# Expert down weights and biases kept on chip, output bias added by VectorE, 23 and 39 expert tiles

## Chip, core and metric

The kernel runs on one core of one Trainium2 chip. The metric is the device time of one execution in microseconds (us); lower is better.
## What is computed

Two transformer layers on x (2048 x 256), each a cross attention to 1601 rows and then a mixture of 8 experts, all in float32. The change lies in the experts:

```python
# layer 0: the best expert of 8 for each row, hidden size 1024, gated
h = x @ w1[e]                      # 256 x 2048
a, g = jnp.split(h, 2, axis=1)
y = jax.nn.silu(a) * g @ w2[e]     # 1024 x 256, kept where e is the row's best, times max_prob
# layer 1: the best two of 8, with biases, and a shared expert
h = jax.nn.gelu(flat @ W1[e] + b1[e], approximate=False)
out = out + combine[:, e:e + 1] * (h @ W2[e] + b2[e])
```

## The kernel before

The phases follow each other with a barrier between them: `project`, `attention0`, `route`, `experts` for layer 0, then `project`, `attention1`, `route`, `experts`, `combine` for layer 1.

`route` (L1295) norms the rows, multiplies them with the router's weights, finds the best one or two experts of each row, and counts. Every expert gets a whole number of tiles of 128 rows. VectorE works out each row's place in the sorted order (`b.slot`) and the expert of every tile (`b.texp`, L1514). GpSimd then scatters the rows to `sorted_in` in HBM with 16 (layer 0) or 32 (layer 1) indirect transfers (L1414), and the barrier waits for them. SP issues the routing's own small loads at the start of the phase and has nothing after them.

`experts` (L1520) runs over T tiles. T comes from `routing`: 16 row tiles (32 in layer 1) plus 7, rounded up to an even number, so 24 and 40. Rows and weights are double-buffered. For each tile t:

- GpSimd copies the tile's expert number into one of four cells (`name`, L1551), when the up product of tile t-2 is done.
- SP (`load_up`, L1577 and L1578; `load_down`, L1585 to L1588) loads the tile's rows, reads the number into a register (`value_load`, L1570), and loads that expert's up weights w1 (2 MB in layer 0, 1 MB in layer 1) and its down weights w2 (1 MB), in layer 1 its two biases too. It stores the finished tile of three tiles back (L1594).
- TensorE transposes the rows (`turn`, L1625), multiplies with w1 (`rise`, L1635: 64 matmul passes in layer 0 and 32 in layer 1), and multiplies the activated result with w2 (`fall`, L1657: 16 passes of 256 columns). In layer 1 two more passes with one row of ones add the output bias (L1660). The order is written out: up product of t+1, transposes of t+2, down product of t.
- VectorE copies the transposed rows out (L1715), in layer 0 multiplies the gate in (L1720), and copies the down product out (L1728). ScalarE does Silu (L1692) or Gelu with the up bias (L1701).

All engines run this as loops over two or four tiles, with semaphore counts computed in registers. `combine` gathers each row's expert outputs and ends the layer.

Of the kernel before, what the change touches and what calls it, by code (L numbers as in the profile page):

```python
# [59 lines left out]
def routing(top):  # L60

    na = NT * top
    nt = na + E - 1
    return na, nt + nt % 2
# [727 lines left out]
def attention0(nc, b, io):  # L792
# [51 lines left out]
    with nc.Block() as block:  # L844
# [13 lines left out]
        def _(sp):  # L858
            def clear_sorted():

                sp.wait_ge(zero, 1)
                n = 0
                for xs in b.xs:
                    flat = xs.rearrange("(p a) d -> p (a d)", p=P)
                    for at in range(0, xs.shape[0] // P * D, DC * QC):
                        sp.dma_start(flat[:, at:at + DC * QC], zeros).then_inc(b.cleared, 16)
                        n += 1
                return n
# [424 lines left out]

def route(nc, b, io, l):  # L1295
# [31 lines left out]
    expd = b.carve([P, NT, E])  # L1327
    n = f"r{l}_"
    s = norm_sems(b, n)
    loaded, turned, copied, kept, prod, evac, chain, onehots, counted, shifted, exped, placed, sent, act_done = (  # L1330
        b.sem(n + x) for x in ("loaded", "turned", "copied", "kept", "prod", "evac", "chain", "onehots",
                               "counted", "shifted", "exped", "placed", "sent", "act_done"))
    NL = 7 if l else 5
    with nc.Block() as block:
        @block.sync
        def _(sp):
# [8 lines left out]
            else:  # L1345
                sp.dma_start(shared_w, io["shared_w"].rearrange("(c p) n -> p c n", p=P)).then_inc(loaded, 16)
                sp.dma_start(shared_b, io["shared_b"].rearrange("(a n) -> a n", a=1).to_broadcast([P, D])
                             ).then_inc(loaded, 16)
            sp.wait_ge(loaded, 16 * (4 + (TC if l == 0 else 2)))
# [69 lines left out]
        def _(dve):  # L1419
# [94 lines left out]
            link(dve.tensor_scalar(b.texp[:, 0:T], owner_f[:, :], float(E - 1), None, ALU.min))  # L1514
            dve.wait_ge(placed, 1)
            if l == 1:
                dve.wait_ge(act_done, 1)

def experts(nc, b, io, l):  # L1520

    _, T = routing(l + 1)
    W = HID * (2 - l)
    NOW = 4
    assert T % NOW == 0
    b.used = b.expert_at
    w1 = [b.carve([P, DC, W]) for _ in range(2)]
    w2 = [b.carve([P, MC, D]) for _ in range(2)]
    b1 = [b.carve([P, MC]) for _ in range(2)]
    b2 = [b.carve([1, D]) for _ in range(2)]  # L1530
    xt = [b.carve([P, D]) for _ in range(2)]
    xT = [b.carve([P, DC, P]) for _ in range(2)]
    gated = [b.carve([P, HID]) for _ in range(2)]
    h = [b.carve([P, MC, P]) for _ in range(2)]
    y = [b.carve([P, D]) for _ in range(2)]
    now = b.carve([1, NOW], u32)
    n = f"e{l}_"
    named, turned, turned_out, up, active, hidden, down, y_out = (
        b.sem(n + x) for x in ("named", "turned", "turned_out", "up", "active", "hidden", "down", "y_out"))

    rows_in, up_in, down_in, stored = (
        [b.sem(f"{n}{x}{k}") for k in range(2)] for x in ("rows_in", "up_in", "down_in", "stored"))
    ND = 1 + 2 * l
    NH = 2
    TURN = b.bank[7]

    with nc.Block() as block:
        @block.gpsimd
        def _(pool):
            def name(t, k):  # L1550
                pool.tensor_copy(now[0:1, k:k + 1], b.texp[0:1, bass.ds(t, 1)]).then_inc(named, 1)  # L1551

            def name_next(t, k):

                pool.wait_ge(up, NH * (t - 1))
                name(t, k)

            for k in range(2):
                name(k, k)  # L1560
            for k in range(2, NOW):
                name_next(k, k)
            with pool.Fori(1, T // NOW) as p:
                for k in range(NOW):
                    name_next(NOW * p + k, k)

        @block.sync
        def _(sp):
            def expert(k):
                return sp.value_load(now[0:1, k % NOW:k % NOW + 1], min_val=0, max_val=E - 1)  # L1570

            def load_up(t, k):

                sp.wait_ge(named, t + 1)
                sp.dma_start(xt[k % 2], b.xs[l][bass.ds(t * P, P), :]).then_inc(rows_in[k % 2], 16)  # L1577
                sp.dma_start(w1[k % 2], io[f"w1_{l}"][bass.ds(expert(k), 1)].rearrange("a (c p) n -> p (a c) n", p=P)  # L1578
                             ).then_inc(up_in[k % 2], 16)

            def load_down(k):

                e = expert(k)
                if l == 1:
                    sp.dma_start(b1[k % 2], io["b1"][bass.ds(e, 1)].rearrange("a p c -> p (a c)")  # L1585
                                 ).then_inc(down_in[k % 2], 16)
                    sp.dma_start(b2[k % 2], io["b2"][bass.ds(e, 1), :]).then_inc(down_in[k % 2], 16)
                sp.dma_start(w2[k % 2], io[f"w2_{l}"][bass.ds(e, 1)].rearrange("a (c p) n -> p (a c) n", p=P)  # L1588
                             ).then_inc(down_in[k % 2], 16)

            def store(t, k):

                sp.wait_ge(y_out, t + 1)
                sp.dma_start(b.ys[l][bass.ds(t * P, P), :], y[k % 2]).then_inc(stored[k % 2], 16)  # L1594

            def advance(t, k):

                load_up(t, k)
                store(t - 3, k - 3)
                load_down(k - 1)  # L1600

            for k in range(2):
                load_up(k, k)
                load_down(k)
            load_up(2, 2)
            advance(3, 3)
            with sp.Fori(1, T // NOW) as p:
                for k in range(NOW):
                    advance(NOW * p + k, k)
            store(T - 3, T - 3)  # L1610
            load_down(T - 1)
            for k in range(2):
                store(T - 2 + k, k)
            for k in range(2):
                sp.wait_ge(stored[k], 16 * (T // 2))

        @block.tensor
        def _(pe):
            def turn(t, k, p):
                pe.wait_ge(rows_in[k], 16 * (p + 1))  # L1620

                if not (isinstance(t, int) and t < 1):
                    pe.wait_ge(turned_out, t)
                for kk in range(DC):
                    mm = pe.transpose(TURN[:, kk * P:(kk + 1) * P], xt[k][:, kk * P:(kk + 1) * P], b.ident[:, :])  # L1625
                mm.then_inc(turned, 1)

            def up_half(t, k, half):

                for part in range(2 - l):  # L1630
                    bank = b.bank[half + 2 * part] if l == 0 else b.bank[2 * k + half]
                    for m in range(MC // 2):
                        for kk in range(DC):
                            at = part * HID + (half * MC // 2 + m) * P
                            mm = pe.matmul(bank[:, m * P:(m + 1) * P], w1[k][:, kk, at:at + P], xT[k][:, kk, :],  # L1635
                                           start=(kk == 0), stop=(kk == DC - 1))
                mm.then_inc(up, 1)

            def rise(t, k, p):
                pe.wait_ge(up_in[k], 16 * (p + 1))  # L1640
                pe.wait_ge(turned_out, t + 1)
                for half in range(NH):

                    before = 1 if l == 0 else 2
                    if not (isinstance(t, int) and t < before):
                        pe.wait_ge(hidden, NH * (t - before + 1))
                    up_half(t, k, half)

            def fall(t, k, p):
                pe.wait_ge(down_in[k], 16 * ND * (p + 1))  # L1650
                pe.wait_ge(hidden, NH * (t + 1))

                if not (isinstance(t, int) and t < 2):
                    pe.wait_ge(y_out, t - 1)
                out = b.bank[4 + k]
                for m in range(MC):
                    mm = pe.matmul(out[:, 0:D], h[k][:, m, :], w2[k][:, m, :], start=(m == 0),  # L1657
                                   stop=(l == 0 and m == MC - 1))
                if l == 1:
                    mm = pe.matmul(out[:, 0:D], b.ones[0:1, :], b2[k], start=False, stop=True)  # L1660
                mm.then_inc(down, 1)

            def pair(p):
                rise(2 * p + 1, 1, p)
                turn(2 * p + 2, 0, p + 1)
                fall(2 * p, 0, p)
                rise(2 * p + 2, 0, p + 1)
                turn(2 * p + 3, 1, p + 1)
                fall(2 * p + 1, 1, p)

            turn(0, 0, 0)
            rise(0, 0, 0)
            turn(1, 1, 0)
            pair(0)
            with pe.Fori(1, T // 2 - 1) as p:
                pair(p)
            rise(T - 1, 1, T // 2 - 1)
            fall(T - 2, 0, T // 2 - 1)
            fall(T - 1, 1, T // 2 - 1)

# [195 lines left out]
```

## Time and profile before

| | |
|---|---|
| median of 3 runs | 2390.53 us (2390.22 to 2391.66) |
| the profiled execution | 2391.16 us, span 2389.0 us |
| PE busy | 2063.0 us, 86% of the span |
| PEld, DVE, ACT, POOL busy | 1051.1, 1337.1, 1217.5, 590.6 us |
| up products (L1635), 2816 passes | 333.1 us busy |
| down products (L1657), 1024 passes | 231.5 us busy |
| bias products (L1660), 80 passes | 27.8 us busy |
| read from HBM, written | 208.33 MB, 38.67 MB |

The busy share is a mean over stages with different limits, so the stages are read one by one. The expert stage of layer 0 lies at about 812 to 1087 us of the span, that of layer 1 at about 1987 to 2325 us. A row of the timeline has its start, its duration, the engine, the line, the operation, what is written from what, the number of instructions that were merged, and in brackets how long the engine was idle before and what ended that.

### The profile page before, as it was taken

All of it is one profiled execution on the core that took longest, in us unless ns stands there. A gap on an engine that the chain in (4) does not pass through costs nothing. (4 is left out here: it accounts for less than half of the span.)

```text
span 2389.0 us, 34867 instructions
## 1 busy us (share of the span) xinstructions
PE 2063.0 (86%) x12892; PEld 1051.1 (44%) x12892; DVE 1337.1 (56%) x2078; ACT 1217.5 (51%) x1716; POOL 590.6 (25%) x351
## 2 busy tenths in 40 slices
PE   7799999999996299996599999999999626999980
PEld 5222322322224299994223333333332425888870
DVE  6588888888884121216588878878773320111116
ACT  3499899898892011113237767767667211222220
POOL 2466666566661200004400000000000031000005
PEclk9899999999996599998769999999999767999995
DMA  8510000000000488887300000000000016888863
GB/s 250 184 70 12 19 8 18 12 19 8 18 1 1 164 306 315 314 292 187 104 4 15 8 14 8 15 8 14 8 2 1 8 48 223 299 291 293 298 207 106
DMA packets 159359, 249.17 MB, mean 104 GB/s; under 512 B 21374, under 2 KB 129446, under 8 KB 153094
## 3 DMA queue, kind: packets, MB, share of 16 engines
q1 hardware_dynamic: 151958, 232.49, 28.6%
q0 software_dynamic: 4608, 12.59, 1.7%
q10 hardware_dynamic: 2672, 2.49, 0.3%
q8 instruction: 75, 1.23, 0.2%
q14 instruction: 46, 0.38, 0.1%
HBM read 208.33 MB, written 38.67 MB: 103 GB/s over the span
## 5 line engine op out<-in xcount | busy, mean ns | idle before, releaser
L990 DVE TENSOR_SCALAR arena<-psum 128x1024 f32<-128x1024 f32 x416 | 492.8, 1220 | 118.2 <-PE psum L954 118.2
L1285 ACT ACTIVATE arena<-psum 128x512 f32<-128x512 f32 x832 | 435.2, 602 | 231.5 <-PE psum L1193 230.9
L1220 DVE TENSOR_REDUCE arena<-psum 128x1 f32<-128x802 f32 (+1 forms) x512 | 481.6, 986 | 126.3 <-PE psum L1163 124.6
L855 POOL TENSOR_TENSOR arena<-arena 128x2048 f32<-128x2048 f32 x112 | 402.7, 3602 | 228.7 <-DVE arena L990 228.7
L906 PE MATMUL psum<-arena 128*32 128x512 f32 x3328 | 400.4, 597 | 2.7 <-ACT arena L1021 2.5
L1021 ACT ACTIVATE arena<-arena 128x2048 f32<-128x2048 f32 x208 | 383.7, 1896 | 1.0 <-POOL arena L855 1.0
L1635 PE MATMUL psum<-arena 128*128 128x128 f32 x2816 | 333.1, 278 | 12.8 <-DMA arena<-in_w 10.6
L1635 PEld LDWEIGHTS psum<-arena 128*128 128x128 f32 x2816 | 325.1, 194 | 27.7 <-DMA arena<-in_w 14.0
L1163 PE MATMUL psum<-arena 99*128 99x512 bf16 (+2 forms) x1024 | 274.7, 352 | 31.2 <-DVE arena L1220 16.0
L1193 PE MATMUL psum<-arena 102*128 102x512 bf16 x832 | 268.2, 386 | 5.0 <-ACT arena L1285 3.1
L1701 ACT ACTIVATE arena<-psum,arena 128x128 f32<-128x128 f32 x320 | 87.3, 383 | 292.7 <-DMA arena<-in_w 202.1
L954 PE MATMUL psum<-arena 96*128 96x512 bf16 x832 | 225.2, 385 | 11.0 <-DMA arena<-q_parts 9.9
L1657 PE MATMUL psum<-arena 128*128 128x256 f32 x1024 | 231.5, 379 | 2.8 <-issue 2.8
L710 PE MATMUL psum<-arena 128*32 128x512 f32 x1664 | 222.5, 607 | 0.1
L1015 ACT ACTIVATE arena<-arena 128x2048 f32<-128x2048 f32 x96 | 183.5, 1911 | 74.1 <-DVE arena L990 67.1
L1657 PEld LDWEIGHTS psum<-arena 128*128 128x128 f32 x1024 | 189.6, 190 | 26.4 <-issue 3.2
L1410 POOL COPY arena<-arena 128x1024 f32 x8 | 8.3, 1039 | 768.8 <-DVE arena L208 768.8
L1163 PEld LDWEIGHTS psum<-arena 99*128 99x128 bf16 x1024 | 78.8, 99 | 269.5 <-DVE arena L1220 190.7
L906 PEld LDWEIGHTS psum<-arena 128*32 128x32 f32 x3328 | 87.7, 108 | 221.3 <-issue 193.2
L954 PEld LDWEIGHTS psum<-arena 96*128 96x128 bf16 x832 | 64.4, 98 | 229.5 <-issue 135.5
L1715 DVE COPY arena<-psum 128x256 f32<-128x256 f32 x64 | 27.0, 422 | 218.7 <-PE psum L1625 218.7
L1692 ACT ACTIVATE arena<-psum 128x512 f32<-128x512 f32 x48 | 28.7, 597 | 236.4 <-PE psum L1635 236.4
(161 smaller groups left out, 1302.3 us busy)
## 6 DMA issues: line engine op xcount, KB each, us to landing
arena<-in_w SPq DMA_DIRECT2D x104, 1024.0 KB, 5.3
arena<-in_w SPq DMA_DIRECT2D x24, 2048.0 KB, 7.5
arena<-q_parts SPq DMA_DIRECT2D x192, 64.0 KB, 2.2
arena<-k_parts SPq DMA_DIRECT2D x24, 416.0 KB, 8.0
sorted_in<-xnT SPq DMA_DIRECT2D x16, 512.0 KB, 8.0
arena<-sorted_in SPq DMA_DIRECT2D x64, 128.0 KB, 3.9
sorted_out<-arena SPq DMA_DIRECT2D x64, 128.0 KB, 2.5
q_parts<-arena SPq DMA_DIRECT2D x24, 256.0 KB, 2.2
```

The lines of the kernel that those rows point to most:

```text
L710: mm = pe.matmul(acc[32 * j:32 * j + 32, :], b.v[:, k, h * HC:h * HC + 32], ring[:, i % nw, :], start=(k == 0), stop=(k == KT - 1))
L855: pool.tensor_tensor(unit(ering, place(c, v, NE)), p, p, ALU.mult).then_inc(squared_pool, 1)
L906: mm = pe.matmul(ACC[g % 2][32 * j:32 * j + 32, :], b.v[:, k, h * HC:h * HC + 32], unit(ring, at)[:, j * QC:(j + 1) * QC], start=False, st ...
L954: mm = pe.matmul(pair(i)[:, QC * (u % 2):QC * (u % 2 + 1)], b.ks[0:ROW_MASK, g * HG + j, k * P:(k + 1) * P], q[0:ROW_MASK, (g % 2) * HG + ...
L990: dve.tensor_scalar(unit(pring, place(c, v, NN))[:, 2 * QC * (i % 2):2 * QC * (i % 2 + 1)], pair(i), 1.0, 1.0, ALU.add, ALU.max).then_inc( ...
L1021: act.activation(e, e, ACT.Abs_reciprocal_sqrt).then_inc(exped, 1)
L1163: mm = pe.matmul(slot[k][:, at - lo:to - lo], q[0:ROW_MAX, h, t * P:(t + 1) * P], b.ks[0:ROW_MAX, h, at:to], start=True, stop=True)
L1193: pe.matmul(b.bank[i % NS1][:, :], b.ks[0:ROWS_ALL, h, k * P:(k + 1) * P], q[0:ROWS_ALL, h, :], start=True, stop=True).then_inc(scored, 1)
L1220: dve.tensor_reduce(mx2[:, m // 2, m % 2:m % 2 + 1], slot[k][:, 0:hi - lo], AX.X, ALU.max).then_inc(mread, 1)
L1285: act.activation(ring[:, i % NW, :], b.bank[i % NS1][:, :], ACT.Exp).then_inc(exped, 1)
L1635: mm = pe.matmul(bank[:, m * P:(m + 1) * P], w1[k][:, kk, at:at + P], xT[k][:, kk, :], start=(kk == 0), stop=(kk == DC - 1))
L1657: mm = pe.matmul(out[:, 0:D], h[k][:, m, :], w2[k][:, m, :], start=(m == 0), stop=(l == 0 and m == MC - 1))
```

## The change

- `routing` no longer rounds up to an even number of tiles: 23 in layer 0 and 39 in layer 1.
- The down weights of all 8 experts (8 MB) have a place of their own at the upper end of the arena, and in layer 1 both biases of all experts too, the output bias on all partitions. `load_resident` loads them on SP in `route`, behind the routing's own loads.
- SP waits in `route` until the tiles' experts are known (`named`), and then loads the up weights of tiles 0 and 1.
- In the expert stage SP loads only rows and up weights. GpSimd's copies are gone: each engine that needs the expert's number reads it from `b.texp` into a register. TensorE reads it ahead of each down product and takes the down weights at an address from that register. In layer 1 ScalarE reads it ahead of each tile's Gelu, and VectorE behind its wait for the down product.
- The output bias is added by VectorE as it takes the down product out of PSUM, in the place of a copy; the two bias passes on TensorE are gone.
- All loops over tiles are written out, with constant semaphore counts. The order on each engine is that of before.

The core of the diff; `turn`, `rise`, `gate`, `turn_out` and the Silu of layer 0 do what they did, with constant counts:

```diff
 def routing(top):
     na = NT * top
-    nt = na + E - 1
-    return na, nt + nt % 2
+    return na, na + E - 1
...
+def load_resident(sp, b, io, l):
+    if l == 1:
+        sp.dma_start(b.b1all, io["b1"].rearrange("e p c -> p e c")).then_inc(b.bias_in, 16)
+        sp.dma_start(b.b2all.rearrange("p e n -> p (e n)"),
+                     io["b2"].rearrange("(a e) n -> a (e n)", a=1).to_broadcast([P, E * D])).then_inc(b.bias_in, 16)
+    for e in range(E):
+        sp.dma_start(b.w2all[:, e], io[f"w2_{l}"][e].rearrange("(c p) n -> p c n", p=P)).then_inc(b.w2_in, 16)
+
+def expert_of(engine, b, t):
+    return engine.value_load(b.texp[0:1, t:t + 1], min_val=0, max_val=E - 1)
+
+def load_up(sp, b, io, l, t):
+    e = expert_of(sp, b, t)
+    sp.dma_start(b.w1[t % 2], io[f"w1_{l}"][bass.ds(e, 1)].rearrange("a (c p) n -> p (a c) n", p=P)
+                 ).then_inc(b.w1_in[t % 2], 16)
...
 def experts(nc, b, io, l):
         def _(sp):
...
+            for t in range(2):
+                load_rows(t)
+            for t in range(2, T):
+                sp.wait_ge(up, NH * (t - 1))
+                load_rows(t)
+                load_up(sp, b, io, l, t)
+                if t >= 3:
+                    store(t - 3)
...
         def _(pe):
...
+            def fall(t):
+                k = t % 2
+                if t == 0:
+                    pe.wait_ge(b.w2_in, 16 * E)
+                e = expert_of(pe, b, t)
+                pe.wait_ge(hidden, NH * (t + 1))
+                if t >= 2:
+                    pe.wait_ge(y_out, t - 1)
+                out = b.bank[4 + k]
+                for m in range(MC):
+                    mm = pe.matmul(out[:, 0:D], h[k][:, m, :],
+                                   b.w2all[:, bass.ds(e, 1), m, :].rearrange("p a n -> p (a n)"), start=(m == 0),
+                                   stop=(m == MC - 1))
-                if l == 1:
-                    mm = pe.matmul(out[:, 0:D], b.ones[0:1, :], b2[k], start=False, stop=True)
                 mm.then_inc(down, 1)
...
         def _(act):
...
+                if l == 1:
+                    e = expert_of(act, b, t)
...
+                            ins = act.activation(h[k][:, at, :], b.bank[2 * k + half][:, m * P:(m + 1) * P],
+                                                 ACT.Gelu, bias=b.b1all[:, bass.ds(e, 1), at:at + 1]
+                                                 .rearrange("p a c -> p (a c)"))
...
         def _(dve):
+            def out(t):
+                k = t % 2
+                dve.wait_ge(down, t + 1)
+                if t >= 2:
+                    dve.wait_ge(stored[k], 16 * (t // 2))
+                if l == 0:
+                    dve.tensor_copy(y[k], b.bank[4 + k][:, 0:D]).then_inc(y_out, 1)
+                else:
+                    e = expert_of(dve, b, t)
+                    dve.tensor_tensor(y[k], b.bank[4 + k][:, 0:D],
+                                      b.b2all[:, bass.ds(e, 1), :].rearrange("p a n -> p (a n)"),
+                                      ALU.add).then_inc(y_out, 1)
...
 def route(nc, b, io, l):
         def _(sp):
...
+            load_resident(sp, b, io, l)
+            sp.wait_ge(named, 1)
+            for t in range(2):
+                load_up(sp, b, io, l, t)
...
-            link(dve.tensor_scalar(b.texp[:, 0:T], owner_f[:, :], float(E - 1), None, ALU.min))
+            dve.tensor_scalar(b.texp[:, 0:T], owner_f[:, :], float(E - 1), None, ALU.min).then_inc(named, 1)
```

## Rows read from the trace of the kernel before

**Rows 1.** Busy time by stretch: start and end, length, each engine, clock, DMA.

```profile
core 0: us, PE busy (x) PEld busy (x) DVE busy (x) ACT busy (x) POOL busy (x), PEclk, DMA share, GB/s
0.00:700.00 700.00, 668.80 (x4532) 210.33 (x4536) 548.04 (x606) 570.44 (x358) 416.84 (x147) 0.99 0.17 53
...
900.00:950.00 50.00, 50.00 (x382) 48.14 (x382) 10.25 (x19) 5.97 (x10) 0.88 (x5) 1.00 0.89 318
...
2100.00:2150.00 50.00, 50.00 (x329) 43.85 (x328) 5.10 (x12) 13.36 (x50) 1.05 (x6) 1.00 0.82 288
```

**Rows 2.** Timeline, TensorE, one tile in the middle of layer 0's expert stage.

```profile
865.03 7.31 PE L1635 MATMUL psum<-arena 128*128 128x128 f32 x64
872.17 0.38 PE L1625 MATMUL psum<-ident,arena 128*128 128x128 f32 x2
...
875.85 7.31 PE L1635 MATMUL psum<-arena 128*128 128x128 f32 x64
```

**Rows 3.** Timeline, TensorE, one tile in the middle of layer 1's expert stage.

```profile
2101.70 0.38 PE L1625 MATMUL psum<-ident,arena 128*128 128x128 f32 x2
...
2105.47 0.69 PE L1660 MATMUL psum<-arena,ones 1*128 1x256 f32 x2
2106.09 3.65 PEld L1635 LDWEIGHTS psum<-arena 128*128 128x128 f32 x32 [0.33 <-issue]
...
2109.77 0.38 PE L1625 MATMUL psum<-ident,arena 128*128 128x128 f32 x2
```

**Rows 4.** Timeline, the start of layer 0's expert stage.

```profile
815.08 0.42 DVE L1715 COPY arena<-psum 128x256 f32<-128x256 f32 x1 [26.55 <-PE psum L1625]
...
821.69 9.02 PE L1635 MATMUL psum<-arena 128*128 128x128 f32 x64 [6.65 <-DMA arena<-in_w]
```

**Rows 5.** Timeline, the start of layer 1's expert stage.

```profile
1990.28 0.42 DVE L1715 COPY arena<-psum 128x256 f32<-128x256 f32 x1 [47.81 <-PE psum L1625]
...
1994.16 6.26 PE L1635 MATMUL psum<-arena 128*128 128x128 f32 x32 [3.92 <-DMA arena<-in_w]
```

**Rows 6.** Timeline, the end of layer 1's expert stage.

```profile
2316.23 2.18 ACT L1701 ACTIVATE arena<-psum,arena 128x128 f32<-128x128 f32 x8 [6.32 <-DMA arena<-in_w]
...
2318.50 3.69 PE L1657 MATMUL psum<-arena 128*128 128x256 f32 x16 [2.83 <-issue]
```

**Rows 7.** Timeline of layer 0's routing (three rows); the page's loads of w1.

```profile
738.60 1.85 SPq L1344 DMA_DIRECT2D arena<-in_gate_bias  x4
...
788.35 0.18 DVE L1514 TENSOR_SCALAR texp<-arena 128x24 uint32<-128x24 f32 x1
...
807.96 0.97 POOL L1414 DMA_INDIRECT sorted_in<-arena,slot  x1 [0.30 <-issue]
...
arena<-in_w SPq DMA_DIRECT2D x24, 2048.0 KB, 7.5
```

**Rows 8.** Lines' sequencer instructions: ns min/median/max, first and last start us.

```profile
L1570 SPq TENSOR_LOAD <-arena x2: 272/370/467, 2102.8 to 2107.1; - x2
...
L1578 SPq DMA_DIRECT2D arena<-in_w x1: 383/383/383, 2103.7 to 2103.7; - x1
...
L174 DVEq FUSED_REGOPS  x18: 69/69/76, 748.7 to 1909.7; - x18
```

**Rows 9.** TensorE's timeline and its sequencer's instructions, two tiles of layer 1.

```profile
2291.62 3.84 PE L1635 MATMUL psum<-arena 128*128 128x128 f32 x32
...
L1654 PEldq ALU_OP  x1: 36/36/36, 2293.9 to 2293.9; - x1
...
L1641 PEldq ALU_OP  x1: 32/32/32, 2295.5 to 2295.5; - x1
...
L1675 PEldq COMPARE_BRANCH  x1: 208/208/208, 2287.6 to 2287.6; - x1
```

**Rows 10.** The page: the queue that fetches instructions; issues of 64 KB loads.

```profile
q8 instruction: 75, 1.23, 0.2%
...
arena<-q_parts SPq DMA_DIRECT2D x192, 64.0 KB, 2.2
```

More of the change, by code:

```diff
@@ L865, in clear_sorted @@
                     flat = xs.rearrange("(p a) d -> p (a d)", p=P)
-                    for at in range(0, xs.shape[0] // P * D, DC * QC):
-                        sp.dma_start(flat[:, at:at + DC * QC], zeros).then_inc(b.cleared, 16)
+                    wide = xs.shape[0] // P * D
+                    for at in range(0, wide, DC * QC):
+                        n_at = min(DC * QC, wide - at)
+                        sp.dma_start(flat[:, at:at + n_at], zeros[:, 0:n_at]).then_inc(b.cleared, 16)
                         n += 1
@@ L1292, in tile_of, with expert_weights @@
     return x[:, bass.ds(c * TC + j, 1), :].rearrange("p a d -> p (a d)")
+def expert_weights(b, l):
+    W = HID * (2 - l)
+    words = E * MC * D + 2 * DC * W + (E * MC + E * D) * l
+    b.used = 41600 - words
+    b.w2all = b.carve([P, E, MC, D])
+    b.w1 = [b.carve([P, DC, W]) for _ in range(2)]
+    if l == 1:
+        b.b1all = b.carve([P, E, MC])
+        b.b2all = b.carve([P, E, D])
+    b.w2_in, b.bias_in = b.sem(f"x{l}_w2_in"), b.sem(f"x{l}_bias_in")
+    b.w1_in = [b.sem(f"x{l}_w1_in{k}") for k in range(2)]
+    return 41600 - words
@@ L1327, in route @@
     expd = b.carve([P, NT, E])
+    low = b.used
+    assert low <= expert_weights(b, l)
     n = f"r{l}_"
     s = norm_sems(b, n)
-    loaded, turned, copied, kept, prod, evac, chain, onehots, counted, shifted, exped, placed, sent, act_done = (
+    loaded, turned, copied, kept, prod, evac, chain, onehots, counted, shifted, exped, placed, sent, act_done, named = (
         b.sem(n + x) for x in ("loaded", "turned", "copied", "kept", "prod", "evac", "chain", "onehots",
-                               "counted", "shifted", "exped", "placed", "sent", "act_done"))
+                               "counted", "shifted", "exped", "placed", "sent", "act_done", "named"))
     NL = 7 if l else 5
@@ L1513, in _ @@
             link(dve.tensor_reduce(owner_f[:, :], owner[:, :, :], AX.X, ALU.add))
-            link(dve.tensor_scalar(b.texp[:, 0:T], owner_f[:, :], float(E - 1), None, ALU.min))
+            dve.tensor_scalar(b.texp[:, 0:T], owner_f[:, :], float(E - 1), None, ALU.min).then_inc(named, 1)
             dve.wait_ge(placed, 1)
+            dve.wait_ge(named, 1)
             if l == 1:
                 dve.wait_ge(act_done, 1)
[L1520 to L1583, printed above, removed]
-                if l == 1:
[L1585 to L1659, printed above, removed]
-                    mm = pe.matmul(out[:, 0:D], b.ones[0:1, :], b2[k], start=False, stop=True)
[L1661 to L1679, printed above, removed]
-        @block.scalar
-        def _(act):
-            def tile(p, k):
-                t = 2 * p + k
-                first = isinstance(p, int) and p == 0
-                for half in range(NH):
-                    act.wait_ge(up, NH * t + half + 1)
-                    if l == 0:
-                        if not first:
-                            act.wait_ge(hidden, NH * (t - 1))
-                        act.activation(gated[k][:, half * 512:(half + 1) * 512], b.bank[half][:, :],
-                                       ACT.Silu).then_inc(active, 1)
-                    else:
-                        if not first:
-                            act.wait_ge(down, t - 1)
-                        act.wait_ge(down_in[k], 16 * ND * (p + 1))
-                        for m in range(MC // 2):
-                            at = half * MC // 2 + m
-                            ins = act.activation(h[k][:, at, :], b.bank[2 * k + half][:, m * P:(m + 1) * P],
-                                                 ACT.Gelu, bias=b1[k][:, at:at + 1])
-                        ins.then_inc(hidden, 1)
-            for k in range(2):
-                tile(0, k)
-            with act.Fori(1, T // 2) as p:
-                for k in range(2):
-                    tile(p, k)
-        @block.vector
-        def _(dve):
-            def turn_out(t, k):
-                dve.wait_ge(turned, t + 1)
-                dve.tensor_copy(xT[k].rearrange("p a q -> p (a q)"), TURN[:, 0:D]).then_inc(turned_out, 1)
-            def gate(t, k):
-                for half in range(NH):
-                    dve.wait_ge(active, NH * t + half + 1)
-                    dve.tensor_tensor(h[k].rearrange("p a q -> p (a q)")[:, half * 512:(half + 1) * 512],
-                                      gated[k][:, half * 512:(half + 1) * 512], b.bank[2 + half][:, :],
-                                      ALU.mult).then_inc(hidden, 1)
-            def out(t, k, p):
-                dve.wait_ge(down, t + 1)
-                dve.wait_ge(stored[k], 16 * p)
-                dve.tensor_copy(y[k], b.bank[4 + k][:, 0:D]).then_inc(y_out, 1)
-            def step(t, k, turned_next=True):
-                if l == 0:
-                    gate(t, k)
-                if turned_next:
-                    turn_out(t + 1, 1 - k)
-            turn_out(0, 0)
-            step(0, 0)
-            step(1, 1)
-            out(0, 0, 0)
-            step(2, 0)
-            out(1, 1, 0)
-            with dve.Fori(1, T // 2 - 1) as p:
-                step(2 * p + 1, 1)
-                out(2 * p, 0, p)
-                step(2 * p + 2, 0)
-                out(2 * p + 1, 1, p)
-            step(T - 1, 1, turned_next=False)
-            out(T - 2, 0, T // 2 - 1)
-            out(T - 1, 1, T // 2 - 1)
```

107 lines of the change are left out of this document (added).

## The prediction

> **What bounds the kernel now.** I read three views in this order. First the busy time by stretch [rows 1]: in the expert stages TensorE is busy 50.00 of 50 us at granted clock 1.00, in layer 0 (tiles of one expert each, from about 815 to 1085 us) as in layer 1 (from about 1990 to 2323 us), while the DMA engines stand at 0.89 and 0.82. So both stages go at TensorE's pace, and fewer bytes alone are worth nothing in their middle. Then the timeline of TensorE, for the period of one tile: in layer 0 the first up product starts at 865.03 and that of the next tile at 875.85, 10.82 us [rows 2]; in layer 1 the transposes start at 2101.70 and 2109.77, 8.07 us [rows 3]. Last the ends of the stages, where TensorE does wait: for the first up weights at both starts [rows 4, 5], and at the end of layer 1, where the last Gelu waits for a down-weight load and the last down product for that Gelu [rows 6].
>
> **The change part by part.** The sum is made against the profiled execution, 2391.16 us (span 2389.0, 2.2 around it); the median of the three runs is 2390.53, 0.6 lower.
>
> *One tile fewer in each layer.* 24 tiles become 23 and 40 become 39, all on TensorE's path: -10.8 us [rows 2] and -8.1 us [rows 3].
>
> *Output bias on VectorE.* In layer 0 a tile is 64 up pairs (weight load and matmul) in 872.17 - 865.03 = 7.14 us, 0.1116 each, and the transposes and the down product take the other 3.68 [rows 2]. Layer 1 has the same shapes with 32 up pairs, 3.57 us; without the bias product its period would be 10.82 - 3.57 = 7.25 us, against 8.07 measured. So the bias is worth 0.82 us a tile: the two passes take 0.62 from their start to the next (2105.47 to 2106.09), and the row of the weight load after them shows 0.33 us of issue gap [rows 3]. The low bound is the 0.62 alone, the high bound 0.69 of work with one gap, 1.02; I take 0.82, from whole periods. 39 tiles x 0.82 = -32.0 us (-24 to -40). VectorE's add replaces a copy from the same bank; VectorE is nearly idle in this stage (5.10 of 50 us [rows 1]), so it costs nothing there.
>
> *First up weights loaded before the barrier.* Two loads of w1 now start when the tiles' experts are known (788.5 in layer 0) and not behind the barrier after the scatter. The first up product then waits for the turned rows only: VectorE copies them from 815.08 to 815.50, and 0.07 us later the product could start, against 821.69: -6.1 us [rows 4]. Layer 1 in the same way: 1990.28 + 0.42 + 0.07 = 1990.77 against 1994.16, -3.4 us [rows 5]. TensorE starts from rest there before and after, so its clock is left out of the difference. The cover is the scatter: it lasts from the naming to 807.96 + 0.97 [rows 7], 20 us; 4 MB of weights and the scatter's own 2 MB are 6.3 MB, at the 318 GB/s that the stage has shown [rows 1] just 20 us. So layer 0 may lose up to 2 us here (0 to +2), layer 1 has twice the scatter and half the weights.
>
> *Down weights and biases resident.* Eight loads of 1 MB go out behind the routing's own small loads, whose last is issued at 738.60 and lasts 1.85 [rows 7]; 8.4 MB at 318 GB/s are 27 us, done near 768, before the naming at 788.35. The small loads stand ahead of them in the same queue; their wait may grow by 0 to 3 us a layer, and I take 0, since they are issued first. The expert stage then needs 2 MB and not 3 MB a tile (layer 0), 1 and not 2 (layer 1). That is off the path, except at the end of layer 1: the last Gelu waited for the last down load, and TensorE stood 2.83 us [rows 6]. That is gone: -2.8 us. Next late there is VectorE's last addition, whose expert's number is now read behind the wait for the product: the chain from the register load to the use takes 0.9 us on SP (2102.8 to 2103.7 [rows 8]): +0.9 us once.
>
> *What the queues carry now.* GpSimd's naming copies go. SP still reads one expert's number and issues rows, w1 and the store of three tiles back; the store's wait stands ahead of the next loads, as before, and is over before the next up product ends. A w1 load issued when the up product of tile t-2 ends has a period and a down product left, 10.82 + 3.68 = 14.5 us in layer 0, and lands 7.5 us after issue [rows 7], with 0.9 before it for the number: hidden, by 6 us. In layer 1 it has 7.25 + 3.68 = 10.9 us and is half the size. ScalarE reads the number ahead of its wait, between two Gelus; VectorE's reading delays only an output that is wanted a tile later.
>
> *The new cost: TensorE's sequencer reads the expert's number for each of the 62 tiles, and its eight down matmuls have an address from a register.* No row of before has a register load on TensorE's queue. From below it costs nothing: the sequencer runs ahead. In layer 1 an up product starts at 2291.62; the sequencer is at the wait of the following down product at 2293.9 [rows 9], when 20 of 32 pairs are done; 12 pairs, 12 x 0.1116 = 1.3 us, and the transposes are still in hand. The load's chain takes 0.9 us [rows 8], so TensorE does not run dry. Behind it the down product runs at 0.21 us a pair, while the sequencer issues its 16 pairs and the 2 of the bias in 1.6 us (2293.9 to 2295.5), at most 0.09 each, so it wins the lead back, even with a register operation (0.07 us on VectorE's queue [rows 8]) for each matmul. The nearest row is the loop's branch: jump and register work on TensorE's sequencer at 2287.6, 0.21 us for the jump alone [rows 9], every second tile, and the periods with and without it are equal. From above: if nothing hides it, 0.9 + 8 x 0.07 = 1.5 us a tile, 92 us. I take 0, from the lead. The loops written out also make longer code; a stretch that is written out already, the first 700 us, has TensorE busy 668.80 us with 4532 matmuls [rows 1], so I take 0 there too.
>
> The sum: 10.8 + 8.1 + 32.0 + 6.1 + 3.4 + 2.8 - 0.9 = 62.3 us. 2391.2 - 62.3 = 2328.9, on the median's footing 2328. The bounds of the bias, the contention and the waits on small loads together give 2318 to 2340.
>
> **The rivals.** *The sequencer becomes the bound.* A tile of layer 1 has 50 pairs, 4.5 us at 0.09; with 0.9 for the load, 8 register operations and a few waits about 6.3 us, under 7.25. If each of the two passes of a matmul has register work of its own and the pairs take 0.106, layer 1 comes to 50 x 0.106 + 0.9 + 16 x 0.07 + 0.2 = 7.5 us and layer 0 to 82 x 0.106 + 2.2 = 10.9: 39 x 0.25 + 23 x 0.1 = 12 us lost, 2340. Fetches of the longer code would lie in the same place: the program fetched 75 packets of code for 34867 instructions [rows 10], one per 465; some 8700 of TensorE in the expert stages would be 19, and each wholly exposed for about 2.2 us (the landing of a 64 KB load [rows 10]) 41 us, 2369. For it: nothing here shows a fetch beside so much DMA traffic. Against: the written-out first 700 us.
>
> The Trainium skill bears on this rival ("TensorE: Matmul & The Clock Gate", What happens when you issue a matmul): with hardware decode off, the sequencer's software spends about 62 ns on a matmul. If a weight load cost as much, a pair would be 0.124 us, and an estimate by that page gives layer 1 some 7.9 us a tile and layer 0 some 11.9, in all about 48 us lost, 2376; its chance lies in this rival's. The 18 pairs in 1.6 us speak against it [rows 9].
>
> *The register load waits until the array is empty.* Slower than before: at each of 62 tiles TensorE would stand for the chain, 0.9 us, the address work, and one issue gap of 0.33 as on a restart [rows 3], about 1.3 us, 81 us in all: 2409. It decides from 62.3 / 62 = 1.0 us a tile. For it: a register load on a computing engine is shown nowhere in the trace. Against: jumps and waits on the same sequencer run ahead of the array, and the load reads memory that TensorE doesn't write.
>
> *The loads don't hide.* If the weights moved into the routing hold up the scatter, the stage starts later by what they take: at the most the 6.1 and 3.4 us are lost again, 2338. That lies within the forecast's bounds.
>
> **How the numbers follow.** Forecast (the lead covers the load; 2318 to 2340): 0.66, time 2328. Sequencer or code fetch in part exposed (2340 to 2380): 0.19. The load empties the array (2390 to 2420): 0.12, nearly all of it slower. What is left, 0.03, are losses that happen to cancel the gain. About 0.2% (5 us) is what a measurement of this kernel can tell from no change. So faster 0.85, same 0.03, slower 0.12. The range 2318 to 2362 holds the forecast and most of the first rival, 8 in 10.
>
> **What would show it.** Right: TensorE at a period of 10.8 us in layer 0 and 7.2 to 7.3 in layer 1; first up products within 0.2 us of VectorE's copy; no gap between the last two down products; the register load on TensorE's queue some 1.3 us ahead of the down product that it serves. Wrong: idle time of TensorE ahead of each down product (the load empties the array, or the lead is shorter than 0.9 us); a longer pitch of the down pairs (register work per pass); gaps at even distances in instructions (code fetch); a later scatter or first product (contention).

## The result and the profile after

The changed kernel takes 2330.75 us (median of 4 runs, 2329.20 to 2332.93), 0.975 of the time of the kernel before (95% interval 0.9733 to 0.9767). The forecast was 2328 us, with a range of 2318 to 2362. The profiled execution took 2332.93 us, span 2331.0, against 2391.16 and 2389.0.

Busy time by stretch (start and end, length, busy time of each engine, clock, DMA share, GB/s), the middles of the two expert stages:

```profile
900.00:950.00 50.00, 50.00 (x376) 47.98 (x375) 9.99 (x19) 5.37 (x9) 0.00 (x0) 1.00 0.61 215
2100.00:2150.00 50.00, 50.00 (x348) 47.24 (x347) 5.94 (x14) 15.97 (x56) 0.00 (x0) 1.00 0.53 184
```

TensorE is busy 50.00 of 50 us, as in [rows 1]; the DMA share fell from 0.89 to 0.61 and from 0.82 to 0.53. The timeline of TensorE gives the period of a tile (up products are now L1398, transposes L1381, down products L1412), from up product to up product in layer 0 and then from transposes to transposes in layer 1:

```profile
861.42 7.31 PE L1398 MATMUL psum<-arena 128*128 128x128 f32 x64
868.56 0.38 PE L1381 MATMUL psum<-ident,arena 128*128 128x128 f32 x2
872.24 7.31 PE L1398 MATMUL psum<-arena 128*128 128x128 f32 x64
...
2096.99 0.38 PE L1381 MATMUL psum<-ident,arena 128*128 128x128 f32 x2
2097.21 3.62 PE L1412 MATMUL psum<-arena 128*128 x16
...
2104.24 0.38 PE L1381 MATMUL psum<-ident,arena 128*128 128x128 f32 x2
```

Layer 0 keeps its 10.82 us [rows 2], with a third of the bytes gone. Layer 1 goes from 8.07 [rows 3] to 7.25 us, and the down product follows the start of the transposes by 0.22 us as before the change (2101.70 and 2101.92 there), so nothing stands idle ahead of it. The timeline at the starts and at the end of layer 1:

```profile
816.99 0.42 DVE L1456 COPY arena<-psum 128x256 f32<-128x256 f32 x1 [26.43 <-PE psum L1381]
817.56 9.54 PE L1398 MATMUL psum<-arena 128*128 128x128 f32 x64 [0.61 <-DVE arena L1456]
...
1977.11 0.42 DVE L1456 COPY arena<-psum 128x256 f32<-128x256 f32 x1 [47.71 <-PE psum L1381]
1977.68 6.16 PE L1398 MATMUL psum<-arena 128*128 128x128 f32 x32 [0.68 <-DVE arena L1456]
...
2256.38 7.07 PE L1412 MATMUL psum<-arena 128*128 x32
...
2264.23 0.43 DVE L1477 TENSOR_TENSOR arena<-psum,arena 128x256 f32<-128x256 f32 x1 [3.03 <-PE psum L1412]
```

The first up products follow VectorE's copy by 0.15 us, where they waited for weights [rows 4, 5]; the last two down products run as one block of 32 passes, without the gap of [rows 6].

Cut at the same marks, the two traces tell where the 58.0 us of span went (a layer's routing starts with SP's first load there, the naming is VectorE's write of the tiles' experts, and a last copy or addition is taken at its start):

| stretch | before | after | difference |
|---|---|---|---|
| start to layer 0's routing | 736.71 | 737.04 | +0.3 |
| routing 0 to the naming of the tiles' experts | 51.64 | 53.34 | +1.7 |
| naming to the first up product | 33.34 | 27.18 | -6.2 |
| first up product to the last copy, layer 0 | 263.14 | 252.84 | -10.3 |
| to layer 1's routing | 789.70 | 790.70 | +1.0 |
| routing 1 to the naming | 67.76 | 68.12 | +0.4 |
| naming to the first up product | 51.87 | 48.46 | -3.4 |
| first up product to the last copy or addition, layer 1 | 328.70 | 286.55 | -42.2 |
| to the end | 66.14 | 66.77 | +0.6 |

The forecast's terms for the fourth and eighth rows were -10.8 and -8.1 - 32.0 - 2.8 + 0.9 = -42.0, for the third and seventh -6.1 and -3.4. Two small losses stand beside them: the second row, which had been put at nothing, and half a microsecond in layer 0's first up product (9.54 us against 9.02 [rows 4]). That product starts at the lower of TensorE's two clock levels, granted clock 0.50 (1.2 GHz) over 817 to 822 us and 0.99 over 822 to 827 (before: 0.50 over 820 to 825 and 0.99 over 825 to 830). The first, fifth and last rows, 1.9 us together, are stretches that the change does not touch.

### The profile page after: what moved, and what is told of

Same layout as the page of the kernel before. It is cut to its first block and busy times, and to the rows that moved or that the text cites. A ratio compares the mean times of both kernels' runs of the same rounds, so it can differ in the third digit from the quotient of the medians.

```text
span 2331.0 us, 33913 instructions
## 1 busy us (share of the span) xinstructions
PE 2014.5 (86%) x12680; PEld 1028.2 (44%) x12680; DVE 1333.2 (57%) x2072; ACT 1217.8 (52%) x1706; POOL 580.7 (25%) x287
## 5 line engine op out<-in xcount | busy, mean ns | idle before, releaser
L1398 PE MATMUL psum<-arena 128*128 128x128 f32 x2720 | 318.5, 278 | 3.5 <-DVE arena L1456 3.5
L1398 PEld LDWEIGHTS psum<-arena 128*128 128x128 f32 x2720 | 317.7, 195 | 7.6 <-issue 4.6
L1412 PE MATMUL psum<-arena 128*128 x992 | 224.1, 380 | 0.0
L1412 PEld LDWEIGHTS psum<-arena 128*128 128x128 f32 x992 | 184.2, 191 | 22.1
L1194 PEld LDWEIGHTS psum<-arena 102*128 102x128 bf16 x832 | 80.1, 98 | 127.2 <-ACT arena L1286 71.8
```

The lines of the kernel that those rows point to most:

```text
L1194: pe.matmul(b.bank[i % NS1][:, :], b.ks[0:ROWS_ALL, h, k * P:(k + 1) * P], q[0:ROWS_ALL, h, :], start=True, stop=True).then_inc(scored, 1)
L1398: mm = pe.matmul(bank[:, m * P:(m + 1) * P], b.w1[k][:, kk, at:at + P], xT[k][:, kk, :], start=(kk == 0), stop=(kk == DC - 1))
L1412: mm = pe.matmul(out[:, 0:D], h[k][:, m, :], b.w2all[:, bass.ds(e, 1), m, :].rearrange("p a n -> p (a n)"), start=(m == 0), stop=(m == MC ...
```

## The experiments

All are edits of the changed kernel, so "slower" is against its 2330.75 us. They were timed in three sets on three chips, and the kernel before, timed beside them, had medians of 2393.39, 2394.07 and 2391.57 us against 2390.53 at first. A difference of 3 or 4 us between medians of two sets is therefore within what the sets differ by, and stretches of the traces are given beside the times.

**The output bias back on TensorE**

```diff
-                                   stop=(m == MC - 1))
+                                   stop=(l == 0 and m == MC - 1))
+                if l == 1:
+                    mm = pe.matmul(out[:, 0:D], b.ones[0:1, :], b.b2all[0:1, bass.ds(e, 1), :]..., start=False, stop=True)
                 mm.then_inc(down, 1)
...
-                if l == 0:
+                if l <= 1:
                     dve.tensor_copy(y[k], b.bank[4 + k][:, 0:D]).then_inc(y_out, 1)
```

> The changed kernel with the output bias of layer 1 back on TensorE: two more passes with one row of ones behind each down product, and VectorE copies as before. Theory (the stage goes at TensorE's pace, the bias is worth 0.82 us a tile): 39 x 0.82 = 32 us slower than the changed kernel, less 0.9 us at the end for VectorE's register load, so 2362 us, and a period of 8.07 us in layer 1. Rival (the gain comes from fewer bytes and the written-out loops, and the bias product was only filling a wait): less than 10 us slower, below 2341.

Measured: 2362.84 us (2359.25 to 2364.60), 32.1 slower. Its timeline, TensorE in layer 1:

```profile
2104.47 0.38 PE L1381 MATMUL psum<-ident,arena 128*128 128x128 f32 x2
...
2108.24 0.69 PE L1418 MATMUL psum<-arena,ones 1*128 x2
...
2112.54 0.38 PE L1381 MATMUL psum<-ident,arena 128*128 128x128 f32 x2
```

The period is 8.07 us again, and layer 1's stretch from the first up product to the last copy is 317.4 us against 286.55, 30.9 longer, where 32.0 - 0.9 was expected. Two passes that the page of the kernel before books at 27.8 us in all are worth some 31 or 32: more than half of the change's gain is this one edit. This run has the loops written out and no copies on GpSimd, and still has the period of the kernel before: in the middle of the stage these two parts of the change are worth nothing either way.

**Even numbers of tiles**

```diff
-    return na, na + E - 1
+    nt = na + E - 1
+    return na, nt + nt % 2
```

> The changed kernel with 24 and 40 tiles, all else as changed. Theory (each tile costs its period on TensorE): 10.8 + 7.25 = 18 us slower than the changed kernel, 2349. Rival (the last, empty tile of each layer runs in the shadow of something else): no difference, 2331.

Measured: 2349.36 us (2345.07 to 2351.40), 18.6 slower. In its trace the two expert stages, from the first up product to the last copy or addition, are 10.0 and 7.3 us longer. A tile costs its period, also the last one.

**First up weights behind the barrier**

```diff
-            sp.wait_ge(named, 1)
-            for t in range(2):
-                load_up(sp, b, io, l, t)
...
             for t in range(2):
                 load_rows(t)
+                load_up(sp, b, io, l, t)
```

> The changed kernel with the first two up-weight loads back behind the barrier, at the start of the expert stage. Theory: 6.1 + 3.4 = 9.5 us slower, 2340, with the first up product waiting for the load in both layers. Rival (the early loads hold up the scatter, so that part of the gain is given back): the scatter would end earlier here and the kernel would be less than 7 us slower.

Measured: 2339.15 us (2337.41 to 2342.73), 8.4 slower. Its timeline has the first up products of both layers:

```profile
824.60 9.28 PE L1399 MATMUL psum<-arena 128*128 128x128 f32 x64 [6.53 <-DMA arena<-in_w]
...
1987.10 6.40 PE L1399 MATMUL psum<-arena 128*128 128x128 f32 x32 [3.61 <-DMA arena<-in_w]
```

The waits of [rows 4, 5] are back: from the naming to the first up product it is 6.2 and 2.9 us longer than in the changed kernel, 9.0 together. Nothing of the early load's worth was given back to the scatter: from the naming to VectorE's copy of the first turned rows, which stands behind the scatter, it is 26.87 and 47.82 us here, 26.61 and 47.89 with the early loads, and 26.73 and 47.99 in the kernel before.

**Down weights streamed again**

```diff
-    for e in range(E):
-        sp.dma_start(b.w2all[:, e], io[f"w2_{l}"][e]...).then_inc(b.w2_in, 16)
...
+            def load_down(t):
+                e = expert_of(sp, b, t)
+                sp.dma_start(b.w2all[:, t % 2], io[f"w2_{l}"][bass.ds(e, 1)]...).then_inc(b.w2_in[t % 2], 16)
...
-                e = expert_of(pe, b, t)
+                pe.wait_ge(b.w2_in[k], 16 * (t // 2 + 1))
...
-                                   b.w2all[:, bass.ds(e, 1), m, :]..., start=(m == 0),
+                                   b.w2all[:, k, m, :], start=(m == 0),
```

> The changed kernel with the down weights streamed again, 1 MB for each tile into two buffers, where the kernel before loaded them; the biases stay on chip, and TensorE has neither a register load nor an address from a register. Theory (DMA traffic and TensorE's register load are both hidden): the periods stay at 10.82 and 7.25 us; 2.8 us are lost at the end of layer 1, where the last load is waited for, and some 2 us come back where the routing's small loads no longer share the DMA engines: 2331 to 2333. Rival (fewer bytes are what made the stage faster): at least 15 us slower, above 2345. Rival (TensorE's register load costs something that is seen nowhere): faster by its cost, below 2326.

Measured: 2331.57 us (2328.72 to 2334.66): no difference. Its stretches, then VectorE's first instruction in layer 1's routing, TensorE's transposes in layer 1 and the last down product:

```profile
900.00:950.00 50.00, 50.00 (x389) 48.32 (x389) 9.65 (x18) 5.37 (x9) 0.00 (x0) 1.00 0.91 325
2100.00:2150.00 50.00, 50.00 (x347) 47.13 (x346) 5.81 (x14) 15.71 (x56) 0.00 (x0) 1.00 0.96 322
```

```profile
1864.28 1.40 DVE L173 BATCH_NORM_STATS2 stats<-x_res 128x6 f32<-128x256 f32 x4 [8.68 <-DMA arena<-in_shared_b]
...
2106.70 0.38 PE L1389 MATMUL psum<-ident,arena 128*128 128x128 f32 x2
...
2113.94 0.38 PE L1389 MATMUL psum<-ident,arena 128*128 128x128 f32 x2
...
2255.75 3.72 PE L1418 MATMUL psum<-arena 128*128 128x256 f32 x16 [0.54 <-DMA arena<-in_w]
```

The title of the change, the resident down weights, is worth nothing measurable here: with them streamed the DMA engines are busy 0.91 and 0.96 of the time, and the periods are the same. Both rivals fall with one run, the saved bytes as a cause and a hidden price of TensorE's register load. Behind the first two tiles of a layer every period agrees with the changed kernel's to 0.01 us. Two numbers were missed. The last load costs 0.5 us, not 2.8. In the kernel before, the last Gelu waited on one count for its biases and the down weights together, and the product waited for the Gelu (2.18 us [rows 6]); with resident biases the Gelu runs, and only the product waits. So of the 2.8 us most came from the biases being there. And the routing's small loads were quicker again in layer 0 alone (8.65 us of waiting); in layer 1, with only the two loads of biases behind them, VectorE waited 8.68 us, longer than in the changed kernel.

**Two and four register loads on TensorE**

```diff
-                e = expert_of(pe, b, t)
+                es = [expert_of(pe, b, t) for _ in range(4)]     # or 2
...
-                                   b.w2all[:, bass.ds(e, 1), m, :]..., start=(m == 0),
+                                   b.w2all[:, bass.ds(es[m % 4], 1), m, :]..., start=(m == 0),
```

> The changed kernel with two loads of the expert's number on TensorE for each tile; even and odd down matmuls take their address from one each. Theory (the sequencer runs some 2.0 us ahead when it reaches the load, and a load takes 0.8 us with its register work, as the trace of the changed kernel shows): 1.6 us still fit, no difference, 2329 to 2333. Rival (a load holds up the array for its own length): 62 x 0.8 = 50 us slower, 2380.

> The changed kernel with four loads of the expert's number on TensorE for each tile. Theory: 3.2 us of sequencer work against a lead of 2.0 leaves the array idle for 1.2 us ahead of each down product: 62 x 1.2 = 74 us slower, about 2405, with the idle time between the transposes and the down product. Rival (a load costs the array nothing at any number, since it is not in its path): no difference, 2331. Rival (each load costs its own length): 62 x 2.4 = 149 us slower than the changed kernel, 2480.

Measured: with two 2331.21 us (2330.45 to 2332.36), no difference; with four 2387.70 (2386.60 to 2388.25), 57 slower. First the changed kernel's own sequencer at one tile (line, engine, instruction, count, ns min/median/max, first and last start), then four loads with the timeline around the same place:

```profile
L1322 PEldq TENSOR_LOAD <-texp x1: 302/302/302, 2095.2 to 2095.2; - x1
...
L1412 PEldq FUSED_REGOPS  x8: 46/46/60, 2096.0 to 2097.0; - x8
```

```profile
L1322 PEldq TENSOR_LOAD <-texp x1: 297/297/297, 2127.6 to 2127.6; - x1
...
L1322 PEldq TENSOR_LOAD <-texp x1: 295/295/295, 2129.5 to 2129.5; - x1
...
2129.33 0.38 PE L1381 MATMUL psum<-ident,arena 128*128 128x128 f32 x2
2130.34 3.71 PE L1412 MATMUL psum<-arena 128*128 x16 [0.64 <-issue]
...
2137.47 0.38 PE L1381 MATMUL psum<-ident,arena 128*128 128x128 f32 x2
```

The down product that this serves starts at 2097.21 in the changed kernel: the sequencer reads 2.0 us ahead (1.98 or 1.99 in all tiles but the last of each layer). With four loads the first is read at 2127.6, the last at 2129.5, so one takes 0.63 us; the array could have started the down product at 2129.33 + 0.22 = 2129.55, and starts at 2130.34. Lead 2.0, work 4 x 0.63 + 0.2 = 2.7, gap 0.8; the product itself runs 0.1 us longer behind the gap. The period is 8.14 us at this tile; its median over the stage is 8.18 against 7.24, in layer 0 11.77 against 10.82, and 62 x 0.94 = 58 is the 57 us. The lead is confirmed from both sides: a load costs nothing while the work fits in the lead (2 x 0.63 + 0.2 = 1.46 us for two), and then what exceeds it. Three were not run. The expectation of 74 took 0.8 us for each load, which is one load with the wait and the address work behind it; those come once.

**Small loads first, and VectorE's read ahead of its wait**

```diff
+            sp.wait_ge(loaded, 16 * (4 + (TC if l == 0 else 2)))
             load_resident(sp, b, io, l)
             sp.wait_ge(named, 1)
             for t in range(2):
                 load_up(sp, b, io, l, t)
-            sp.wait_ge(loaded, 16 * (4 + (TC if l == 0 else 2)))
...
             def out(t):
+                if l == 1:
+                    e = expert_of(dve, b, t)          # in the second of the two runs only
                 dve.wait_ge(down, t + 1)
...
-                    e = expert_of(dve, b, t)
```

> The changed kernel, where SP waits in the routing until the small loads have landed before it issues the resident weights. Theory (the eight loads of 1 MB slowed the small loads that VectorE waits for, 10.30 against 8.59 us in layer 0 and 7.64 against 6.85 in layer 1): 1.7 + 0.8 = 2.5 us faster than the changed kernel, 2328, with those two waits at the values of the kernel before. Rival (those waits vary on their own): no difference, 2331.

> As the run before, and VectorE reads the expert's number ahead of its wait for the down product, not behind it. Theory: 0.8 us less at the end of layer 1, where the last addition stands on the path, and nothing elsewhere: 2327 to 2328. Rival (VectorE's register load delays the rows of the next tile too): several us faster.

Measured: 2327.66 us (2327.45 to 2328.57) and 2326.79 (2323.34 to 2329.16). VectorE's first instruction of each routing, in the kernel before, the changed kernel, and with the small loads first:

```profile
744.79 1.41 DVE L174 BATCH_NORM_STATS2 stats<-x_res 128x6 f32<-128x256 f32 x4 [8.59 <-DMA arena<-in_gate_bias]
...
1880.87 1.41 DVE L174 BATCH_NORM_STATS2 stats<-x_res 128x6 f32<-128x256 f32 x4 [6.85 <-DMA arena<-in_shared_b]
```

```profile
746.85 1.41 DVE L173 BATCH_NORM_STATS2 stats<-x_res 128x6 f32<-128x256 f32 x4 [10.30 <-DMA arena<-in_gate_bias]
...
1868.24 1.41 DVE L173 BATCH_NORM_STATS2 stats<-x_res 128x6 f32<-128x256 f32 x4 [7.64 <-DMA arena<-in_shared_b]
```

```profile
743.54 1.41 DVE L173 BATCH_NORM_STATS2 stats<-x_res 128x6 f32<-128x256 f32 x4 [8.60 <-DMA arena<-in_gate_bias]
...
1862.77 1.41 DVE L173 BATCH_NORM_STATS2 stats<-x_res 128x6 f32<-128x256 f32 x4 [6.85 <-DMA arena<-in_shared_b]
```

The waits are back at the old values, so the loads issued behind did slow those ahead of them, by 1.7 and 0.8 us. The other traces bear this out. In layer 0 VectorE waits 9.7 to 10.4 us in the seven with the bulk loads issued right behind, and 8.6 to 8.7 in the five without. In layer 1 it waits 7.6 to 7.8 us in those seven, and 6.4 to 7.1 where no bulk load stands behind; the 8.68 of the run with down weights streamed say that the two loads of biases are enough there. What reaches the naming of the tiles' experts is less: the stretch from the routing's start is 51.65 us in layer 0 against 53.34, in layer 1 67.73 against 68.12, and layer 1's lies within its spread (67.3 to 68.4 in the seven). The time went down by 3.1 us for 2.5, which is within what two sets differ by; but all five times with the small loads first (2327.45 to 2328.57) lie below all four of the run with two register loads (2330.45 to 2332.36), which belongs to the same set. VectorE's early read shows in the timeline of the second run, at the end of the last two down products:

```profile
2250.65 7.07 PE L1412 MATMUL psum<-arena 128*128 x32
...
2257.88 0.42 DVE L1478 TENSOR_TENSOR arena<-psum,arena 128x256 f32<-128x256 f32 x1 [3.03 <-PE psum L1412]
```

The addition starts 0.16 us behind the product (2257.72), in the changed kernel 0.78 (2263.45 to 2264.23): 0.6 us, less than the medians of two runs can tell apart. The rival's several us did not come.

**A control, and the transposes of tile 1 earlier**

```diff
                     mm.then_inc(up, 1)
+                    if t == 0 and half == 0:
+                        turn(1)
...
             rise(0)
-            turn(1)
```

with tile 1's copy moved ahead of the first gating on VectorE, on top of the two edits above.

> The changed kernel itself once more, beside the next run on the same chip. Expected: the ratio to the kernel before of the first measurement, 0.975 (0.9733 to 0.9767); it bounds how far medians of different calls can be set against each other.

> Small loads first and VectorE's register load ahead of its wait, as in the two runs before, and the transposes of tile 1 moved between the halves of the first up product, with their copy ahead of the first gating. Theory (the second up product waits 1.6 us in layer 0 and 0.6 us in layer 1 for that copy, in the trace of the changed kernel): 2.2 us less than the run without the move, and with 1.7 + 0.8 + 0.8 us of the other two edits about 5 us under the control of this call. Rival (the first up products run at the low clock and the waits only shift): no difference to the run without the move, 3 us under the control.

Measured: the control 2330.84 us, ratio 0.9743 (0.9730 to 0.9757), as in the first measurement; the edit 2324.47 (2322.14 to 2330.97), ratio 0.9720 (0.9703 to 0.9738). It is the lowest median of all, 6.4 us under the control, but the two intervals overlap. The timeline says what the move itself did:

```profile
823.85 7.38 PE L1398 MATMUL psum<-arena 128*128 128x128 f32 x64 [1.50 <-DVE arena L1465]
...
1975.64 6.12 PE L1398 MATMUL psum<-arena 128*128 128x128 f32 x48
```

In layer 1 the second up product follows the first without a gap (48 passes in one block), as expected. In layer 0 the wait stayed, 1.50 us for 1.57, with another name: it is now the gating (L1465) that ends last. The up product waits for both, and the profile had named only the later. So that part of the expectation was wrong. From the first up product to the first down product it is 0.7 us shorter in layer 1 and 0.8 in layer 0, and in layer 0 0.5 of that comes from the first up product itself, which ran faster in this trace. So the move is worth some 1 us, not 2.2.

## Why the prediction was right

**The bound.** Right, and shown twice: the periods did not move with the bytes, neither when they fell (the changed kernel) nor when the down weights were streamed at a DMA share of 0.96. That last number also says how near the other bound is.

**Tiles and bias.** Predicted 18.9 us for the two tiles on the old periods, 18.1 of it in the undone form on the new ones; measured 18.6 in time and 17.3 in the trace. The bias was put at 0.82 us a tile from whole periods of the two layers, between 0.62 and 1.02; the period fell by 0.82, and undoing it cost 32.1 us in time and 30.9 in the trace. The step that mattered was to take the worth from periods, not from the busy time of the row, which leaves out the idle time around the passes.

**Starts and end.** 6.1 and 3.4 us predicted, 6.2 and 3.4 in the trace; undone, 8.4 in time and 9.0 in the trace. The end of layer 1 came as predicted (-42.2 for -42.0 in the stretch); its cause was named too coarsely. The 2.8 us were put down to the down load, and 0.5 of them are; the rest was the Gelu, which waited for that load only because its biases were counted with it.

**The new cost on TensorE.** Taken at nothing from the sequencer's lead of about 1.3 us and the transposes. The direction was right, and the size was on the safe side: the lead is 2.0 us, and two loads fit in it. Neither rival came: no gap stands ahead of the down product, and the register work is one operation of 0.05 us for each matmul of two passes (8 for 16 passes). These eight also answer the rival of a sequencer that becomes the bound: one stands ahead of each matmul, and the first and last start at 2096.0 and 2097.0, so seven times one register operation and two pairs of weight load and matmul took the sequencer 1.0 us, 0.15 each and 0.07 for a pair.

For that rival the prediction drew on the Trainium skill ("TensorE: Matmul & The Clock Gate", What happens when you issue a matmul), which gives about 62 ns of sequencer work for a matmul with hardware decode off. The trace does not agree with 62 ns for each weight load and each matmul, which would be 0.124 us for a pair against the 0.07 here; the page does not say it of weight loads, and no run shows which decode was in use.

**Code written out.** 102 packets of code were fetched, 75 before [rows 10], and no gap in the expert stages goes with them: behind the first two tiles every period is 10.82 us in layer 0 and 7.24 or 7.25 in layer 1.

**What was off.** 2328 was forecast, 2330.75 measured. The mis-sized term is the wait on the routing's small loads, put at 0 with bounds of 0 to 3 us a layer and the argument that they are issued first: it was 1.7 and 0.8 us, of which 1.7 and at most 0.4 reach the naming, and the run with small loads first takes 3.1 us off. That order of issue protects a load was the wrong step. A smaller one was to leave TensorE's clock out of the starts: layer 0's first up product took 0.5 us more, with the rise of the granted clock later within it. The remainder, 1.9 us, lies in stretches that the change does not touch, and its cause stays open: layer 0's routing starts between 733.6 and 738.5 us in the twelve traces, without a pattern in the edits.

## What to carry to other kernels

Read a stage's worth per edit from periods at its bounding engine; the busy time of a group hides the idle time that its shape makes. Moving transfers off a stage whose bound is TensorE buys headroom only, and bulk loads moved into an earlier phase are better held until that phase's own small loads have landed (1.7 us in layer 0 here). A register read on TensorE's queue is free while it and its address work are shorter than the sequencer's lead, which can be read from the trace as the distance between the sequencer's instruction and the matmul it stands in front of.

## What the runs showed of the hardware

- Two matmul passes with a single weight row cost TensorE 0.82 us a tile, nearly twice the 2 x 0.22 of passes of the same width with 128 rows (16 of them in 3.46 us, 2097.21 to 2100.67 in the changed kernel). The weight loads on both sides show an issue gap of 0.33 us (2105.47 and 2106.09 in the kernel before, the second in [rows 3]).
- A register load takes about 0.30 us on the queues of TensorE and VectorE and 0.28 on ScalarE (changed kernel), and the engine's work goes on meanwhile; with its two following register instructions it is 0.63 us on TensorE's sequencer (the run with four loads).
- TensorE's sequencer reads 2.0 us ahead of the down product in these stages, which is 16 pairs of weight load and matmul of the up product and the two transposes.
- Loads of 1 MB issued behind small loads on the same queue lengthened VectorE's wait for these from 8.6 to between 9.7 and 10.4 us in layer 0, and from between 6.4 and 7.1 to between 7.6 and 7.8 us in layer 1; there the loads of biases alone made it 8.7.
